# A recommendation tower on one core: ids spread by TensorE, the hot tables split over more tiles, grams cut into quarters

## The chip, the core and the metric

The kernel runs on one core of one Trainium2 chip. The metric is the device time of one execution in microseconds (us), with the data in the chip's memory at the start and the result there at the end. The median of three runs of the kernel before is 117.6 us.

The engines are named as in the profile: PE is TensorE, PEld its weight loads, DVE is VectorE, ACT is ScalarE, POOL is GpSimd and SP is SyncE, which here only issues transfers.

## The reference

512 samples have 26 ids each. Each id picks one row of 128 numbers from its own table. Twelve tables have 1000 rows; the others have 1250 to 125000. With the dense features this gives 27 vectors of 128 numbers per sample. The 351 dot products of all pairs of them, with the dense features, go through three layers.

```python
e = jnp.stack([tbl_0[ids[:, 0]], ..., tbl_25[ids[:, 25]]], axis=1)        # 512 x 26 x 128
combined = jnp.concatenate([dense[:, None, :], e], axis=1)                # 512 x 27 x 128
inter = jnp.einsum('bfd,bgd->bfg', combined, combined)[:, iu, ju]         # 351 pairs, iu < ju
h = jnp.concatenate([dense, inter, dense], axis=1)                        # 512 x 607
h = jnp.maximum(h @ W_top1 + b_top1, 0.0)                                 # 512
h = jnp.maximum(h @ W_top2 + b_top2, 0.0)                                 # 256
y = h @ W_top3                                                            # 1
```

## The kernel before, in words

The batch is four tiles of 128 samples. Everything between the rows and layer 1 needs the vectors transposed: 128 partitions are the 128 numbers of a vector, and the free dimension is sample by slot (`xT`, seen as `xs`).

There are two ways for a row to get there. **Cold** rows are gathered by an indirect transfer of POOL, one for each table and tile (L315, `rows`), and PE turns four of them at a time by transposes into a bank of `pA` (stage F, L448); ACT or DVE copies them to `xT` (L209). **Hot** rows come from whole tables of 1000 rows. Two hot tables make a duo, and each duo takes 8 steps of stage H, 48 steps in all. A step covers 125 rows of the two tables: DVE compares the ids, which stand in every partition (`idb`), with that partition's row number (L386, `onehot`), and PE multiplies the piece of the table by that one-hot matrix (L435). The table goes in as two parts of reduced precision, `tab_hi` (a cast on ACT, L332) and `tab_lo` (the rest, a subtraction on DVE, L377), so a step is four matmuls of as many columns as samples are wanted. Four steps make a half, which is what one transfer of `tab` and one `tab_hi` and `tab_lo` cover. A duo's sums are copied to `xT` by ACT or DVE (L197, L201).

`HOT` gives each hot table with the tile from which it is hot: nine serve all four tiles and three serve tiles 2 and 3. For the tiles ahead of that the table is gathered. So tiles 0 to 3 gather 17, 17, 14 and 14 tables, 62 gathers in all, which POOL issues one after the other in the order of the tiles. Steps of the first four duos have 1024 one-hot columns, those of the fifth 768 and of the sixth 512.

The ids reach all partitions by transfers: SP issues, ahead of each duo's table, one that reads the duo's ids from memory for each of 128 partitions (L267, 512 KB for 1024 ids).

After the rows of a tile, stage G makes the products of all pairs (L467: 256 matmuls of 32 rows by 28 columns, four samples a group; two halves, `pGG`), P turns them (L479), ACT and DVE pick the pairs (`zs`, L231, L238), Z turns those back (L492) to `zT` (L243), then come layer 1 (L507, 16 matmuls), layer 2 (L518, 8) and layer 3 (L527).

PE, ACT and DVE each run their share of one list, which is written by hand. Steps H0 to H39 come with the F stages that `BEHIND_STEP` names; then comes `PLAN`, in which `F2:1` is the third group of tile 1 and `1:0` layer 1 of tile 0. `A_USES` and `G_USES` count the uses of a bank along this list, and the waits follow from them. DVE makes one-hots three steps ahead of PE, in a ring of four. PE starts with 14 matmuls of the identity with itself (L532), whose result nobody reads.

Layer 1 and the grams share the banks of `pGG`, so in `PLAN` a half of layer 1 and a half of a gram take turns: `1:0 G0:1 2:0 G1:1 3:0`.

Of the kernel before, what the change touches and what calls it, by code (L numbers as in the profile page):

```python
# [16 lines left out]
HOT = tuple((f, 0) for f in (3, 5, 6, 10, 11, 12, 13, 16, 20)) + tuple((f, 2) for f in (21, 22, 25))  # L17
# [12 lines left out]
class Duo:  # L30


    def __init__(self, k):
        pair = HOT[2 * k:2 * k + 2][::-1]
        self.tables = tuple(f for f, _ in pair)
        self.first = tuple(first for _, first in pair)
        self.slot = NF - 2 - 2 * k
        self.col0 = tuple(P * first for first in self.first)
        self.width = tuple(B - c for c in self.col0)
        self.at = (0, self.width[0])  # L40
        self.cols = sum(self.width)
        self.copies = 1 if self.first[0] == self.first[1] else 2
        self.needed = min(self.first)
# [4 lines left out]
ID0 = [sum(d.cols for d in DUOS[:k]) for k in range(ND + 1)]  # L48
STEPS = ND * HC

# [20 lines left out]
TAB_RING, PART_RING, OH_RING = 5, 3, 4  # L71
OH_AHEAD = 3
WARM_UP = 14
# [3 lines left out]
BEHIND_STEP = {9: "F0:0", 14: "F1:0", 19: "F2:0", 24: "F3:0", 26: "F4:0", 31: "F0:1", 36: "F1:1"}  # L77
PLAIN = 40
PLAN = ("H40 H41 H42 H43 F2:1 G0:0 G1:0 H44 H45 P:0 F3:1 H46 Z:0 H47 F4:1 1:0 G0:1 2:0 G1:1 3:0 "
        "F0:2 P:1 F1:2 Z:1 F2:2 1:1 F3:2 G0:2 2:1 G1:2 3:1 F0:3 P:2 F1:3 Z:2 F2:3 1:2 F3:3 "  # L80
        "G0:3 2:2 G1:3 3:2 P:3 Z:3 1:3 2:3 3:3")
# [8 lines left out]
def schedule():  # L90
    for q in range(PLAIN):
        yield "H", 0, q
        yield from stages(BEHIND_STEP.get(q, ""))
    yield from stages(PLAN)

# [5 lines left out]
def uses(parts_of):  # L101

    out, count = {}, [0, 0]
    for what, t, n in schedule():
        for part, j in parts_of(what, n, sum(count)):
            out[what, t, part] = (j, count[j])
            count[j] += 1
# [4 lines left out]
A_USES = uses(lambda what, n, v: [(n, v % 2)] if what == "F" else [(0, v % 2), (1, (v + 1) % 2)] if what == "P" else [])  # L112
G_USES = uses(lambda what, n, v: [(n, n)] if what == "G" else [(0, 0), (1, 1)] if what == "1" else [])
# [15 lines left out]
def build(nc, ids_p, hot_ids, hot_tab, tables, dense_t, W1p, W1d, W2p, small, out):  # L129
# [3 lines left out]
    with ExitStack() as ctx:  # L133
# [13 lines left out]
        idb = sb("idb", [P, ID0[ND]], i32)  # L147
# [25 lines left out]
        pHot = [pGG, pZZ, pHH]  # L173
        pY = pZ[0][0:1, P:2 * P]

        s_idx, s_dT, s_zd, s_wd, s_wdd, s_w1, s_w2, s_sm = (sem("s_idx"), sem("s_dT"), sem("s_zd"), sem("s_wd"),
                                                            sem("s_wdd"), sem("s_w1"), sem("s_w2"), sem("s_sm"))
        s_idb = [sem(f"s_idb{k}") for k in range(ND)]
# [6 lines left out]
        g_full, g_free = [sem("g_full0"), sem("g_full1")], [sem("g_free0"), sem("g_free1")]  # L185
        s_first = sem("s_first")
# [5 lines left out]
        def evacuate_hot(eng, copy, k, which):  # L192
            d = DUOS[k]
            eng.wait_ge(s_step, HC * (k + 1))
            if d.copies == 1:
                t0 = d.first[0]
                copy(xs[:, t0:, :, d.slot:d.slot + 2],  # L197
                     pHot[k % 3][:, :].rearrange("p (f t c) -> p t c f", f=2, t=NT)[:, t0:, :, :]).then_inc(s_hot[k], 1)
            else:
                t0 = d.first[which]  # L200
                copy(xs[:, t0:, :, d.slot + which],  # L201
                     pHot[k % 3][:, which * 512 + d.col0[which]:(which + 1) * 512].rearrange("p (t c) -> p t c", c=P)
                     ).then_inc(s_hot[k], 1)
# [8 lines left out]
        def evacuate_gram(eng, copy, j, t):  # L212
            _, use = G_USES["G", t, j]
            eng.wait_ge(g_full[j], use + 1)
# [30 lines left out]

        def evacuate_layer1(eng, relu, j, t):
            _, use = G_USES["1", t, j]
            eng.wait_ge(g_full[j], use + 1)
            if t:
                eng.wait_ge(l2_full[1], t)  # L250
            for i in range(UH):
                n = j * UH + i
                last = relu(h1[:, n, :], pG[j][:, i * P:(i + 1) * P], sm[:, n:n + 1])
            last.then_inc(g_free[j], 1)
# [10 lines left out]
        def _(sp):  # L265
            def load_ids(k):
                sp.dma_start(idb[:, ID0[k]:ID0[k + 1]],  # L267
                             hot_ids[0, ID0[k]:ID0[k + 1]].partition_broadcast(P)).then_inc(s_idb[k], 16)

            def load_half(h):  # L270
                if h >= TAB_RING:
                    sp.wait_ge(s_lo, splits_of(h - TAB_RING)[-1] + 1)
                for i in splits_of(h):
                    _, c, e = SPLITS[i]
                    sp.dma_start(tab[:, h % TAB_RING, c:e, :, :], hot_tab[:, h, c:e, :, :]).then_inc(s_tab[i], 16)
# [8 lines left out]
            load_half(3)  # L284
            for k in range(2, ND):
                load_ids(k)
                load_half(2 * k)
                load_half(2 * k + 1)
                if k == 2:
                    sp.dma_start(wd[:, :, :], W1d[:, :, :]).then_inc(s_wd, 16)  # L290
                    sp.dma_start(zT[KP:P, :, :, :],
                                 dense_t.rearrange("(m i) b -> i m b", m=NM)).then_inc(s_zd, 16)
                if k == 3:
                    sp.dma_start(sm[:, :], small[:, :]).then_inc(s_sm, 16)
                    sp.dma_start(w1[0:KP, :, :], W1p[:, :, :]).then_inc(s_w1, 16)
                    sp.dma_start(w2[:, :, :], W2p[:, :, :]).then_inc(s_w2, 16)
# [23 lines left out]
        def _(act):  # L320
# [5 lines left out]
            def high_parts(h):  # L326
                for i in splits_of(h):
                    _, c, e = SPLITS[i]
                    act.wait_ge(s_tab[i], 16)
                    if h >= PART_RING:  # L330
                        act.wait_ge(s_step, HALF * (h - PART_RING + 1))
                    copy(tab_hi[:, h % PART_RING, c:e, :, :], tab[:, h % TAB_RING, c:e, :, :]).then_inc(s_hi, 1)  # L332
# [3 lines left out]
            high_parts(0)  # L336
            high_parts(1)
            for stage, t, n in schedule():
                if stage == "H":
                    if n % HALF == 0 and n // HALF + 2 < NHALF:  # L340
                        high_parts(n // HALF + 2)
                    if n == 5:
                        act.wait_ge(s_dT, 16)
                        copy(xs[:, :, :, 0], dT[:, :].rearrange("p (t c) -> p t c", t=NT)).then_inc(s_slot0, 1)
                    if n % HC == 1 and n > HC:
                        evacuate_hot(act, copy, n // HC - 1, 0)
                    if n == STEPS - 1:
                        evacuate_hot(act, copy, ND - 1, 0)
                elif stage == "F" and ((t, n) in ON_SCALAR or A_USES["F", t, n][0] == 0):
                    evacuate_features(act, copy, t, n)  # L350
                elif stage == "G" and n == 0:
# [5 lines left out]
                elif stage == "1":  # L357
# [3 lines left out]
                elif stage == "2":  # L361
                    evacuate_layer2(act, relu, 0, t)
                elif stage == "3":
# [4 lines left out]
        def _(dve):  # L368
# [11 lines left out]
            def one_hot(q):  # L380
                k, c = divmod(q, HC)
                if c == 0:
                    dve.wait_ge(s_idb[k], 16)
# [6 lines left out]
            dve.wait_ge(s_const, 1)  # L390
# [3 lines left out]
            for stage, t, n in schedule():  # L394
                if stage == "H":
# [6 lines left out]
                    if n % HC == 1 and n > HC and DUOS[n // HC - 1].copies == 2:  # L402
                        evacuate_hot(dve, copy, n // HC - 1, 1)
                    if n == 41:
# [4 lines left out]
                elif stage == "G" and n == 1:  # L409
# [5 lines left out]
                elif stage == "1":  # L415
# [3 lines left out]
                elif stage == "2":  # L419
# [3 lines left out]
        def _(pe):  # L423
            mm, tr = nc.tensor.matmul, nc.tensor.transpose

            def hot(q):
                k, c = divmod(q, HC)
                d = DUOS[k]
                if c == 0 and k >= 3:
# [171 lines left out]
```

## Time and profile before

| | |
|---|---|
| median of 3 runs | 117.6 us (117.05 to 118.56) |
| profiled execution: its time | 118.04 us |
| profiled execution: span from the first to the last instruction | 116.2 us |
| PE busy | 99.9 us (86%) |
| PE weight loads busy | 84.6 us (73%) |
| DVE busy | 59.4 us (51%) |
| ACT busy | 40.3 us (35%) |
| POOL busy | 63.4 us (55%) |
| moved by DMA | 16.02 MB |

The page cuts the span into 40 slices of 2.9 us. A digit is the busy share in tenths, and the last row is the traffic in each slice:

```profile
PE   4957999999999969988898999579888898885992
DVE  0019999999999499999233221223201332033020
POOL 2777877777777777777777777777700000000000
PEclk9997699999999999999999999999999999999999
DMA  2999999999999952221512122112110000000000
GB/s 73 190 384 391 391 391 344 269 365 266 241 345 380 383 192 58 61 51 45 138 49 73 45 51 66 52 45 73 48 28 0 6 6 0 6 0 6 0 0 1
```

PE is busy nearly throughout, but matmuls overlap and their ends are modelled, so a busy PE may still be slow; the distance from one start to the next is the better measure. DVE is full up to slice 19, the DMA engines up to slice 15 and POOL up to slice 28.

### The profile page before, as it was taken

How to read it: one execution, taken by the hardware profiler on the slowest of the kernel's cores; microseconds unless marked ns; L12 is line 12 of the kernel's file. 1: busy time of each engine (PE TensorE's matmuls, PEld its weight loads, DVE VectorE, ACT ScalarE, POOL GpSimd, SP SyncE). 2: the span in 40 equal slices, each digit the busy share in tenths (PEclk: the TensorE clock that was granted, in tenths of full speed). 3: DMA queues.
4: the chain of work that ended last, by engine and by line, in shares of the span. 5: the costliest groups of instructions: out<-in, count | busy, mean ns of one | idle time of the engine just before them, and what ended most of it. 6: DMA issues, size and time to landing. Idle time of an engine off the chain costs nothing.

```text
span 116.2 us, 3559 instructions
## 1 busy us (share of the span) xinstructions
PE 99.9 (86%) x1558; PEld 84.6 (73%) x1558; DVE 59.4 (51%) x107; ACT 40.3 (35%) x75; POOL 63.4 (55%) x69
## 2 busy tenths in 40 slices
PE   4957999999999969988898999579888898885992
PEld 4945778878888758767778889358787587863980
DVE  0019999999999499999233221223201332033020
ACT  5025357624830677820105313043211532123210
POOL 2777877777777777777777777777700000000000
PEclk9997699999999999999999999999999999999999
DMA  2999999999999952221512122112110000000000
GB/s 73 190 384 391 391 391 344 269 365 266 241 345 380 383 192 58 61 51 45 138 49 73 45 51 66 52 45 73 48 28 0 6 6 0 6 0 6 0 0 1
DMA packets 6049, 16.02 MB, mean 138 GB/s; under 512 B 1745, under 2 KB 2001, under 8 KB 5938
## 3 DMA queue, kind: packets, MB, share of 16 engines
q1 hardware_dynamic: 4050, 11.73, 31.1%
q0 software_dynamic: 1984, 4.07, 12.2%
q8 instruction: 12, 0.20, 0.7%
q14 instruction: 3, 0.02, 0.1%
HBM read 15.52 MB, written 0.00 MB: 134 GB/s over the span
## 4 chain that ended last, share of the span: by engine, by line
PE 70%; DVE 13%; issue 6%; DMA 5%; ACT 3%; SPq 1%; DVEq 0%
PE pGG L507 13%; PE pGG L435 13%; PE pGG L467 12%; PE pHH L435 8%; DVE onehot L386 8%; PE pZZ L518 7%; PE pZZ L435 6%; PE pA L448 5%; DMA tab<-in_hot_tab 5%; DVE tab_lo L377 3%; PE pA L479 2%; PE pZZ L492 2%; PE pZZ L527 2%; ACT xT L209 1%; DVE xT L201 1%
## 5 line engine op out<-in xcount | busy, mean ns | idle before, releaser
L315 POOL DMA_INDIRECT rows<-in_tbl,idx x62 | 62.6, 1009 | 20.0 <-issue 18.6
L386 DVE TENSOR_SCALAR onehot<-idb,row_of 128x1024 fp32r<-128x1024 int32 (+2 forms) x48 | 31.6, 710 | 0.0
L332 ACT CAST tab_hi<-tab 128x1024 fp32r<-128x1024 f32 (+2 forms) x14 | 13.0, 933 | 19.5 <-DMA tab<-in_hot_tab 18.3
L377 DVE TENSOR_TENSOR tab_lo<-tab,tab_hi 128x1024 fp32r<-128x1024 f32 (+2 forms) x14 | 14.9, 1066 | 9.0 <-ACT tab_hi L332 9.0
L467 PE MATMUL pGG<-xT 128*32 128x28 f32 x1024 | 13.8, 196 | 3.6 <-issue 1.3
L435 PE MATMUL pGG<-onehot,tab_hi 128*128 128x512 f32 x32 | 13.9, 435 | 3.0 <-DVE onehot L386 3.0
L467 PEld LDWEIGHTS pGG<-xT 128*32 128x32 f32 x1024 | 11.6, 109 | 6.2 <-issue 5.2
L507 PE MATMUL pGG<-zT,w 128*128 128x128 f32 x128 | 15.2, 277 | 0.9 <-ACT zT L243 0.6
L507 PEld LDWEIGHTS pGG<-zT,w 128*128 128x128 f32 x128 | 14.6, 192 | 1.8 <-ACT zT L243 1.4
L435 PE MATMUL pGG<-onehot,tab_lo 128*128 128x512 f32 x32 | 13.5, 422 | 0.0
L435 PE MATMUL pZZ<-onehot,tab_hi 128*128 128x512 f32 (+1 forms) x32 | 11.8, 380 | 0.2 <-DVE onehot L386 0.2
L448 PE MATMUL pA<-ident,rows 128*128 128x128 f32 x62 | 10.0, 277 | 1.9 <-issue 1.6
L435 PE MATMUL pZZ<-onehot,tab_lo 128*128 128x512 f32 (+1 forms) x32 | 11.5, 365 | 0.0
L435 PE MATMUL pHH<-onehot,tab_hi 128*128 128x512 f32 (+1 forms) x32 | 10.7, 349 | 0.4 <-DVE onehot L386 0.4
L209 ACT COPY xT<-pA 128x512 f32<-128x512 f32 (+1 forms) x12 | 7.8, 647 | 7.9 <-PE pA L448 7.9
L435 PEld LDWEIGHTS pGG<-onehot,tab_hi 128*128 128x128 f32 x32 | 6.5, 204 | 5.4 <-DVE tab_lo L377 3.5
L372 DVE TENSOR_SCALAR h<-pGG,sm 128x128 f32<-128x128 f32 x8 | 2.4, 347 | 15.4 <-PE pGG L507 15.4
L435 PE MATMUL pHH<-onehot,tab_lo 128*128 128x512 f32 (+1 forms) x32 | 10.3, 336 | 0.0
L448 PEld LDWEIGHTS pA<-ident,rows 128*128 128x128 f32 x62 | 7.3, 140 | 3.8 <-issue 2.1
L518 PE MATMUL pZZ<-h,w 128*128 128x128 f32 x64 | 8.2, 281 | 0.0
L219 ACT COPY gram<-pGG 128x448 f32<-128x448 f32 x4 | 2.1, 532 | 16.6 <-PE pGG L467 16.6
L518 PEld LDWEIGHTS pZZ<-h,w 128*128 128x128 f32 x64 | 7.5, 191 | 0.1
(41 smaller groups left out, 90.4 us busy)
## 6 DMA issues: line engine op xcount, KB each, us to landing
tab<-in_hot_tab SPq DMA_DIRECT2D x11, 512.0 KB, 12.5
idb<-in_hot_ids SPq DMA_DIRECT2D x4, 512.0 KB, 10.0
rows<-in_tbl,idx POOLq DMA_INDIRECT x62, 5.4
w<-in_W1p SPq DMA_DIRECT2D x1, 768.0 KB, 17.4
wd<-in_W1d SPq DMA_DIRECT2D x1, 512.0 KB, 11.8
w<-in_W2p SPq DMA_DIRECT2D x1, 512.0 KB, 18.7
idb<-in_hot_ids SPq DMA_DIRECT2D x1, 384.0 KB, 19.5
tab<-in_hot_tab SPq DMA_DIRECT2D x2, 128.0 KB, 6.0
```

The source lines that it names most:

```text
L209: copy(xs[:, t, :, COLD0 + i:COLD0 + i + count], pA[j][:, 0:count * P].rearrange("p (f c) -> p c f", f=count)).then_inc(a_free[j], 1)
L315: pool.indirect_dma_start(rows[:, ROW0[t] + i, :], None, tables[f], bass.IndirectOffsetOnAxis(ap=idx[:, t, f:f + 1], axis=0)).then_inc(s_r ...
L332: copy(tab_hi[:, h % PART_RING, c:e, :, :], tab[:, h % TAB_RING, c:e, :, :]).then_inc(s_hi, 1)
L372: return nc.vector.tensor_scalar(dst, src, bias, 0.0, ALU.add, ALU.max)
L377: nc.vector.tensor_tensor(tab_lo[:, h % PART_RING, c:e, :, :], tab[:, h % TAB_RING, c:e, :, :], tab_hi[:, h % PART_RING, c:e, :, :].bitcas ...
L386: nc.vector.tensor_scalar(onehot[:, q % OH_RING, 0:DUOS[k].cols], idb[:, ID0[k]:ID0[k + 1]], row_of[:, c:c + 1], None, ALU.is_equal).then_ ...
L435: last = mm(pHot[k % 3][:, i * 512 + d.col0[i]:(i + 1) * 512], buf[:, q // HALF % PART_RING, c % HALF, i, :], onehot[:, q % OH_RING, d.at[ ...
L448: last = tr(pA[j][:, f * P:(f + 1) * P], rows[:, ROW0[t] + i + f, :], ident[:, :])
L467: last = mm(pG[j][q * WIDE:(q + 1) * WIDE, i * NA:(i + 1) * NA], xT[:, t, c:c + WIDE], xT[:, t, c:c + NA], start=True, stop=True)
L479: last = tr(pA[j][:, i * P:(i + 1) * P], gram[:, n * NM:(n + 1) * NM, :].rearrange("p m g -> p (m g)"), ident[:, :])
L507: last = mm(pG[half][:, i * P:(i + 1) * P], w1[:, m, n * P:(n + 1) * P], zT[:, m, t, :], start=(m == 0), stop=(m == NM - 1))
L518: last = mm(pZ[n][:, 0:P], w2[:, k, n * P:(n + 1) * P], h1[:, k, :], start=(k == 0), stop=(k == H1 // P - 1))
```

## The change

- `HOT` now has six tables for all tiles, four for tiles 1 to 3 and two for tiles 2 and 3. One-hot columns of a step are 1024 in three duos, 768 in two and 512 in one. Tiles gather 20, 16, 14 and 14 tables: 64 gathers.
- The 26 rows of ids are loaded once (`idt`, 26 by 512) and cast (`idr`). A new stage I multiplies them by a column of the identity, spread over 128 columns, so that row `f` comes out in all partitions of a `pA` bank; ACT copies it to a ring of three buffers `idb`, now in floating point. For duo 0 DVE copies one of the two.
- Grams and layer 1 are cut into quarters (`PARTS` is 4), and layer 1 has banks of its own (`pHH`). Duos use banks by `DUO_BANKS`, so that the last three leave `pGG` free and the grams of tile 0 run between steps H29 and H36.
- `PLAN` sets a quarter of tile t's layer 1 ahead of a quarter of tile t+1's gram, layer 2 behind them, layer 3 behind the turned pairs of the next tile.
- The rings of `tab` go from 5 to 6, the transfers are issued in another order, and the 14 warm-up matmuls become 4 and, behind the first stage I, 6.

```diff
-HOT = tuple((f, 0) for f in (3, 5, 6, 10, 11, 12, 13, 16, 20)) + tuple((f, 2) for f in (21, 22, 25))
+HOT = (tuple((f, 0) for f in (3, 5, 6, 10, 11, 12)) + tuple((f, 1) for f in (13, 16, 20, 21))
+       + tuple((f, 2) for f in (22, 25)))
...
+DUO_BANKS = (0, 1, 2, 1, 2, 1)
...
-TAB_RING, PART_RING, OH_RING = 5, 3, 4
+TAB_RING, PART_RING, OH_RING, IDB_RING = 6, 3, 4, 3
 OH_AHEAD = 3
-WARM_UP = 14
+WARM_UP = (4, 6)
...
+BEHIND_STEP = {2: "I:1", 6: "F0:0", 10: "I:2", 11: "F1:0", 16: "F2:0", 18: "I:3", 21: "F3:0"}
...
-PLAN = ("H40 H41 H42 H43 F2:1 G0:0 G1:0 H44 H45 P:0 F3:1 H46 Z:0 H47 F4:1 1:0 G0:1 2:0 G1:1 3:0 "
...
+PLAN = ("H24 H25 I:4 H26 H27 F4:0 H28 H29 G0:0 H30 H31 G1:0 H32 H33 G2:0 F0:1 H34 I:5 H35 G3:0 H36 F1:1 H37 H38 H39 "
+        "H40 H41 H42 H43 H44 H45 H46 H47 P:0 F2:1 F3:1 Z:0 F0:2 "
...
+        def evacuate_ids(eng, copy, k, part):
+            d = DUOS[k]
+            j, use = A_USES["I", k, part]
+            eng.wait_ge(a_full[j], use + 1)
+            if k >= IDB_RING:
+                eng.wait_ge(s_oh, HC * (k - IDB_RING + 1))
+            copy(idb[:, k % IDB_RING, d.at[part]:d.at[part] + d.width[part]],
+                 pA[j][:, 0:d.width[part]]).then_inc(a_free[j], 1)
...
             sp.dma_start(idx[:, :, :], ids_p[:, :, :]).then_inc(s_idx, 16)
-            load_ids(0)
-            load_half(0)
-            load_half(1)
-            load_ids(1)
-            load_half(2)
+            sp.dma_start(idt[:, :], ids_t[:, :]).then_inc(s_idt, 16)
+            for h in range(TAB_RING):
+                load_half(h)
...
+            dve.wait_ge(s_const, 3)
+            copy(ident_r[:, :], ident[0:NS, 0:NS]).then_inc(s_idr, 1)
+            dve.wait_ge(s_idt, 16)
+            copy(idr[:, :], idt[:, :]).then_inc(s_idr, 1)
+            evacuate_ids(dve, copy, 0, 1)
...
-                nc.vector.tensor_scalar(onehot[:, q % OH_RING, 0:DUOS[k].cols], idb[:, ID0[k]:ID0[k + 1]],
+                nc.vector.tensor_scalar(onehot[:, q % OH_RING, 0:DUOS[k].cols], idb[:, k % IDB_RING, 0:DUOS[k].cols],
                                         row_of[:, c:c + 1], None, ALU.is_equal).then_inc(s_oh, 1)
...
+            def ids_to_partitions(k):
+                if k == 0:
+                    pe.wait_ge(s_idr, 2)
+                d = DUOS[k]
+                for part, f in enumerate(d.tables):
+                    j, use = A_USES["I", k, part]
+                    if use:
+                        pe.wait_ge(a_free[j], use)
+                    mm(pA[j][:, 0:d.width[part]], ident_r[:, f:f + 1].to_broadcast([NS, P]),
+                       idr[:, d.col0[part]:], start=True, stop=True).then_inc(a_full[j], 1)
```

PE's own order shows the moves. In its rows, as in all below, `L` is the line of the kernel that the row belongs to, then come the operation, output and inputs, and `x` the count. This is the start of PE's program, first of before, then of the change:

```order
L532 MATMUL pA<-ident 128x128 x14
L435 MATMUL pGG<-onehot,tab_hi 128x512
L435 MATMUL pGG<-onehot,tab_lo 128x512
```

```order
L569 MATMUL pHH<-ident 128x128 x4
L466 MATMUL pA<-idr,ident_r 128x512 x2
L573 MATMUL pHH<-ident 128x128 x6
L452 MATMUL pGG<-onehot,tab_hi 128x512
L452 MATMUL pGG<-onehot,tab_lo 128x512
```

The spreading of the ids stands ahead of the first step, with warm-up on both sides. The second place is the gram of tile 0: before, it came behind step H43, on columns of the sixth duo (256 a matmul):

```order
L435 MATMUL pHH<-onehot,tab_lo 128x256
L448 MATMUL pA<-ident,rows 128x128 x4
L467 MATMUL pGG<-xT 32x28 x128
L435 MATMUL pHH<-onehot,tab_hi 128x256
```

In the change it stands in pieces between steps of the fourth and fifth duo (384 columns a matmul):

```order
L452 MATMUL pZZ<-onehot,tab_lo 128x384
L496 MATMUL pGG<-xT 32x28 x32
L452 MATMUL pHH<-onehot,tab_hi 128x384
...
L452 MATMUL pHH<-onehot,tab_lo 128x384
L496 MATMUL pGG<-xT 32x28 x32
L476 MATMUL pA<-ident,rows 128x128 x4
```

The gram moved from the end of the hot steps to their middle. The third place is layer 1 of tile 2 with the gram of tile 3, before:

```order
L507 MATMUL pGG<-zT,w 128x128 x16
L448 MATMUL pA<-ident,rows 128x128 x2
L467 MATMUL pGG<-xT 32x28 x64
L518 MATMUL pZZ<-h,w 128x128 x8
L467 MATMUL pGG<-xT 32x28 x64
L527 MATMUL pZZ<-h,sm 1x128 x2
```

And in the change:

```order
L543 MATMUL pHH<-zT,w 128x128 x12
L476 MATMUL pA<-ident,rows 128x128 x6
L543 MATMUL pHH<-zT,w 128x128 x4
L496 MATMUL pGG<-xT 32x28 x32
L555 MATMUL pZZ<-h,w 128x128 x2
L496 MATMUL pGG<-xT 32x28 x32
L555 MATMUL pZZ<-h,w 128x128 x2
```

The last rows of tile 3 (the six transposes) now come inside layer 1 of tile 2, and the gram waits for them.

## Rows read from the trace of the kernel before

**Rows 1.** Chain that ended last, in order: start us, us, what
```profile
1.67 6.06 DMA tab<-in_hot_tab
...
20.66 0.44 PE pA L448 x4
...
64.44 3.81 PE pGG L507 x32
...
78.54 0.61 PE pZZ L492 x4
...
79.71 3.82 PE pGG L507 x32
...
89.92 0.45 PE pZZ L527 x4
...
100.46 1.98 PE pZZ L518 x16
...
107.55 3.81 PE pGG L507 x32
...
```

**Rows 2.** Timeline of DVE to 31 us: start, us, engine, line, what
```profile
8.26 0.42 DVE L377 TENSOR_TENSOR tab_lo<-tab,tab_hi 128x256 fp32r<-128x256 f32 x1 [7.37 <-ACT tab_hi L332]
...
15.86 2.85 DVE L386 TENSOR_SCALAR onehot<-idb,row_of 128x1024 fp32r<-128x1024 int32 x4
...
26.44 1.20 DVE L377 TENSOR_TENSOR tab_lo<-tab,tab_hi 128x1024 fp32r<-128x1024 f32 x1
...
30.34 1.21 DVE L377 TENSOR_TENSOR tab_lo<-tab,tab_hi 128x1024 fp32r<-128x1024 f32 x1
```

**Rows 3.** Timeline of PE: H6, H24, two fifth-duo steps, two sixth-duo steps
```profile
16.79 0.47 PE L435 MATMUL pGG<-onehot,tab_hi 128*128 128x512 f32 x1
...
34.71 0.39 PE L435 MATMUL pGG<-onehot,tab_hi 128*128 128x512 f32 x1
...
44.91 0.28 PE L435 MATMUL pZZ<-onehot,tab_hi 128*128 128x256 f32 x1
...
45.61 0.28 PE L435 MATMUL pZZ<-onehot,tab_hi 128*128 128x256 f32 x1
...
50.71 0.28 PE L435 MATMUL pHH<-onehot,tab_hi 128*128 128x256 f32 x1
...
51.19 0.28 PE L435 MATMUL pHH<-onehot,tab_hi 128*128 128x256 f32 x1
```

**Rows 4.** Windows of PE: stretch, length, busy (count), granted clock, DMA share, GB/s
```profile
10.30:13.40 3.10, 3.10 (x9) 0.50 1.02 381
13.40:53.00 39.60, 38.10 (x190) 1.00 0.80 257
```

**Rows 5.** Timeline: grams of tile 0 and 3, pairs of tile 3, layers
```profile
54.36 5.27 PE L467 MATMUL pGG<-xT 128*32 128x28 f32 x256 [0.48 <-DVE xT L201]
...
99.18 1.28 PE L467 MATMUL pGG<-xT 128*32 128x28 f32 x128 [0.90 <-issue]
...
104.71 0.95 PE L479 MATMUL pA<-ident,gram 128*128 128x128 f32 x7 [0.40 <-issue]
```

**Rows 6.** Timeline of POOL: gathers 1 and 62
```profile
2.99 1.10 POOL L315 DMA_INDIRECT rows<-in_tbl,idx  x1 [1.42 <-DMA idx<-in_ids_p]
...
83.22 0.94 POOL L315 DMA_INDIRECT rows<-in_tbl,idx  x1 [0.30 <-issue]
```

**Rows 7.** Windows of POOL, gathers alone: stretch, length, busy (count), clock, DMA, GB/s
```profile
12.00:42.00 30.00, 23.14 (x23) 0.97 1.02 335
56.00:82.00 26.00, 19.60 (x22) 1.00 0.25 64
```

**Rows 8.** Gathers from issue to landing, 50 to 84 us
```profile
DMA to landing us min/median/max: 2.5/2.6/3.5
```

**Rows 9.** Groups by line and shape: busy us, mean ns, idle before
```profile
L209 ACT COPY xT<-pA 128x512 f32<-128x512 f32 x11 | 7.3, 668 | 7.9 <-PE pA L448 7.9
```

**Rows 10.** DMA issues of the page: KB each, us to landing
```profile
idx<-in_ids_p SPq DMA_DIRECT2D x1, 52.0 KB, 2.0
```

More of the change, by code:

```diff
@@ L41, in __init__ @@
         self.cols = sum(self.width)
-        self.copies = 1 if self.first[0] == self.first[1] else 2
-        self.needed = min(self.first)
+        self.needed = self.first[0]
+        assert self.first[0] == self.first[1]
 DUOS = [Duo(k) for k in range(NH // 2)]
 ND = len(DUOS)
-ID0 = [sum(d.cols for d in DUOS[:k]) for k in range(ND + 1)]
 STEPS = ND * HC
+DUO_BANKS = (0, 1, 2, 1, 2, 1)
+BEFORE = [max([i for i in range(k) if DUO_BANKS[i] == DUO_BANKS[k]], default=None) for k in range(ND)]
 NM = 4
@@ L104, in uses @@
     for what, t, n in schedule():
-        for part, j in parts_of(what, n, sum(count)):
+        for part, j in parts_of(what, t, n, sum(count)):
             out[what, t, part] = (j, count[j])
@@ L190, in build, with evacuate_hot @@
         s_out = sem("s_out")
-        def evacuate_hot(eng, copy, k, which):
+        def evacuate_hot(eng, copy, k):
             d = DUOS[k]
+            t0 = d.needed
             eng.wait_ge(s_step, HC * (k + 1))
[L195 to L203, printed above, removed]
+            copy(xs[:, t0:, :, d.slot:d.slot + 2],
+                 pHot[k][:, :].rearrange("p (f t c) -> p t c f", f=2, t=NT)[:, t0:, :, :]).then_inc(s_hot[k], 1)
         def evacuate_features(eng, copy, t, n):
@@ L345, in _ @@
                     if n % HC == 1 and n > HC:
-                        evacuate_hot(act, copy, n // HC - 1, 0)
+                        evacuate_hot(act, copy, n // HC - 1)
                     if n == STEPS - 1:
-                        evacuate_hot(act, copy, ND - 1, 0)
+                        evacuate_hot(act, copy, ND - 1)
+                elif stage == "I" and t:
+                    for part in range(2):
+                        evacuate_ids(act, copy, t, part)
                 elif stage == "F" and ((t, n) in ON_SCALAR or A_USES["F", t, n][0] == 0):
                     evacuate_features(act, copy, t, n)
-                elif stage == "G" and n == 0:
+                elif stage == "G" and n == PARTS // 2 - 1:
                     evacuate_gram(act, copy, 0, t)
@@ L401, in _ @@
                         low_part(splits_of(n // HALF + 2)[0])
-                    if n % HC == 1 and n > HC and DUOS[n // HC - 1].copies == 2:
-                        evacuate_hot(dve, copy, n // HC - 1, 1)
-                    if n == 41:
+                    if n == 33:
                         dve.wait_ge(s_wd, 16)
@@ L428, in hot @@
                 d = DUOS[k]
-                if c == 0 and k >= 3:
-                    pe.wait_ge(s_hot[k - 3], DUOS[k - 3].copies)
+                if c == 0 and BEFORE[k] is not None:
+                    pe.wait_ge(s_hot[BEFORE[k]], 1)
                 pe.wait_ge(s_lo, splits_before(q))
@@ L487, in pairs_to_partitions @@
                 if t:
[L488 to L489 removed]
+                    for j in range(2):
+                        pe.wait_ge(l2_free[j], t)
+                else:
+                    pe.wait_ge(s_hot[5], 1)
                 for j in range(2):
@@ new lines, in layer2 @@
+            def layer2(t, part):
+                half, n = divmod(part, H2 // P)
+                if t == 0 and part == 0:
+                    pe.wait_ge(s_w2, 16)
+                if n == 0:
+                    pe.wait_ge(h_free[half], t + 1)
+                for k in range(half * UH, (half + 1) * UH):
+                    last = mm(pZ[n][:, 0:P], w2[:, k, n * P:(n + 1) * P], h1[:, k, :],
+                              start=(k == 0), stop=(k == H1 // P - 1))
+                if half:
+                    last.then_inc(l2_full[n], 1)
```

212 lines of the change are left out of this document (106 added, 106 removed), and 4 rows, old and new, of the table PLAN.

## The prediction, made before the changed kernel was run

> **What bounds the kernel now.** I read the share of busy time first, and it does not decide: PE is busy to the end. The chain of waits says more. It begins with a transfer of the first piece of table, 6.06 us from issue to landing, behind the 512 KB of spread ids [rows 1]; everything up to the first one-hot waits for it. The timeline of DVE then shows no idle time for a long stretch: `tab_lo` of the first piece starts at 8.26, and a half (one subtraction, four one-hots) repeats every 3.90 us, from 26.44 to 30.34 [rows 2]. PE's step H6 starts at 16.79, just when its one-hot is there (two of the four that start at 15.86 take 0.71 each, behind one of the former group), so up to H6 the kernel is bound by DVE and by when DVE starts [rows 2, 3]. From H6 to H24 PE needs 17.92 us for 18 steps and three groups of transposes: PE is the bound by a little [rows 3]. The clock was at its lower level of 1.2 GHz from 10.3 to 13.4, behind 2 us in which PE had nothing to do, and at 2.4 GHz afterwards [rows 4]. The low stretch cost little, as DVE was the bound. Then come the narrower steps, and 5.27 us for the gram of tile 0, where 128 matmuls of tile 3 take 1.28 us, so a whole gram needs 2.56 [rows 5]. POOL's gathers, 62 of them, end near 84, ahead of need [rows 6].
>
> **The sum: the start.** The ids' 512 KB no longer stand ahead of the table. The first small transfer lands 2.0 us after issue [rows 10]; the next, `idt`, is issued at about 1.2 and should land by 3.4, the first table piece by 4.3. The cast of `idt`, two matmuls of 512 columns at the lower clock (0.45 each, twice the 0.23 of one at 2.4 GHz) and a copy of 512 columns (0.67 [rows 9]) put `tab_lo` of the first piece at 5.3 instead of 8.26. DVE's chain from there to H6 took 8.53 us and is the same work: H6 at 13.85, **2.95 us earlier**. PE's six warm-ups between need 2.5 at the lower clock and end near 7.2; H0 was then ready at 6.5, so they cost H0 0.7, but not H6. Bounds: nothing gained if `idt` lands as late as the table piece did (a gain of 0.4, as that copy work follows), 3.5 if it lands sooner.
>
> **H6 to H24.** 17.92 us as before, plus one more group of transposes (0.44 [rows 1]), the ids of duo 2 (two matmuls of 0.23 and 0.08 for the switch, 0.54) and of duo 3 (384 columns each, 0.43): 19.3 us, H24 at 33.15 instead of 34.71. DVE needs 3.90 a half, 17.6 us, which hides beside it. ACT takes the id copies; it has room (35% busy).
>
> **H24 to H47.** Before, these were 8 steps of 1024, 8 of 768 and 8 of 512 columns. Now 16 of 768 at 0.70 (44.91 to 45.61) and 8 of 512 at 0.48 (50.71 to 51.19) [rows 3]: 11.2 + 3.8. In between stand three groups of transposes (1.3), two more sets of ids (0.75) and the gram of tile 0 in four pieces: 0.64 each by the rate of tile 3 and 0.08 for the switch, 2.9. The bounds of the four are 2.6 and 5.3 [rows 5]; I take the low side, because a piece is 128 instructions with its weight loads and two wide steps follow, in which new instructions can come. The sum is 20.0, and I add 0.8 for waits that two engines this close to each other leave. DVE has 4 subtractions, 21 one-hots and 2 us of copies: 17 us, hidden. H47 ends at 54.0.
>
> On that slow gram: the rows show it at twice the time of the later ones [rows 5]. The Trainium skill (Runtime: NRT & Kernel Launch, Instruction fetch mechanics) says instructions come in blocks of 256 and that crossing a block is mostly hidden. By that rule the cutting into quarters would win nothing and the four pieces would cost 5.3, the sum 2.3 us more; I go by the difference between the rows.
>
> **The tail.** P, two groups of transposes, Z and one more group follow; from the row of Z to that of layer 1 it took 1.17 (78.54 to 79.71 [rows 1]), and ahead of Z stand P (seven transposes at 0.11) and ACT's copies: 3.4 us. Layer 1 of tile 0 starts at 57.4 instead of 64.44. Each later period is layer 1 3.81, a gram in four pieces 2.9, layer 2 1.98 [rows 1], 8.7 together, and the turn between tiles: P, transposes, layer 3 (0.45), Z and 1.17, which makes 3.65 and 3.2 for the first two, and 2.84 for the last (104.71 to 107.55 [rows 1, 5]). Before, the three periods took 43.11 together (64.44 to 107.55 [rows 1]). Layer 1 of tile 1 starts at 69.7, of tile 2 at 81.6.
>
> Here a new wait appears. The last group of rows is now needed inside layer 1 of tile 2, at 81.6 + 2.9 + 0.44 = 84.9. Two gathers more are issued. Before, the 62nd went out at 83.22 [rows 6], and at 1.25 apart that makes the 64th 85.7. In the first part they stood 1.30 apart, while the DMA engines were full, and 1.25 with them nearly idle (23 in 30 us, 22 in 26 [rows 7]). The spread ids were 2.7 MB, the new transfers are 0.2. With 2.5 MB less to move I take 2 us off: 83.7, landing 2.5 later [rows 8] at 86.2. **PE waits 1.3 us.** Behind it, in line: transposes 0.25, the last quarter of layer 1 0.95, gram 2.9, layer 2 1.98, turn 2.84, and from the last layer 1 to the end 8.65 as before (107.55 to 116.2). 86.2 + 17.6 = 103.8 us of span.
>
> The profiled execution took 118.04 for a span of 116.2; the sum gives 105.6 for it, and the median of the runs was 0.4 lower. **I forecast 105.3 us**, with a range of its own of 103 to 107.
>
> **The rivals.**
> 1. *The gathers keep their pace.* What spaces them early may not be the DMA load but DVE, since the one-hots run in that same stretch. Then the 64th lands at 85.7 + 2.5 = 88.2, 2 us later, and the end follows one for one: 107.3. For it: the slow gathers and the one-hots end at about the same time as the traffic, so the rows cannot separate the two. The Trainium skill (SBUF — State Buffer, SBUF: two separate sides) has this rule: while DVE runs in a mode that uses both ports, GpSimd cannot write descriptors. By that rule this rival's time is the right one. Chance 0.2.
> 2. *The start is not won and the grams stay slow.* `idt` lands with the early gathers' crowd (gain 0.4, 2.5 us lost), the pieces of the gram run at the rate of the gram of tile 0 (2.3 us more). H47 ends 4.8 later, and the gathers are then no limit. Without the wait of 1.3 the span was 102.5; so it is 107.3 and the time 108.8, or 109.5 with some more from the later grams. Chance 0.15.
> 3. *The one-hots lose their rate: slower than before.* The ids are now fp32, not int32, and no row shows a one-hot from fp32. A one-hot of 1024 takes 0.71; the subtraction over 1024 elements, from fp32, 1.13 to 1.21 [rows 2]. With one-hots at 1.28, halfway between that and twice 0.71, and less in proportion for the narrow ones, DVE needs 51 us for them (24, 16 of three quarters and 8 of half the size), 14 for the subtractions and 2 for copies, from 5.3 on. H47 ends near 73, 19 later: 123 us. It decides from 1.16 us a one-hot on, where the time would be that of before. Against it: element size and memory are the same. Chance 0.04.
> 4. *No wait for rows at all*, all pieces at their low bound: 103 or below. Chance 0.06.
> 5. *The change does not do what it says*, grams or ids held by a wait that I missed, so that the tail keeps its periods: it wins only in the start and by the hot steps, 5 to 7 us, 111 to 113. Chance 0.05.
>
> **How the numbers follow.** The forecast has 0.5. The range 103 to 109.5 holds it with rivals 1 and 2, about 8 in 10. A measurement of this kernel tells 2% from no change, 115.2 and 120.0. Below 115.2 are all cases but the third and a part of what I have not thought of: faster 0.93, within 2% 0.03, slower 0.04.
>
> **What would show each step.** In the profile after: `tab_lo` of the first piece at about 5.3 and H6 at 13.9; one-hots of 1024 at 0.71 apart; H24 at 33; pieces of the first gram at 0.64 each, without pauses called issue; H47's end at 54; layer 1 at 57.4, 69.7 and 81.6; and ahead of the last transposes a wait for rows, with the 64th gather issued near 83.7. The forecast falls if DVE stays the bound beyond H24, or if the wait for rows is over 3 us. Were PE's clock at its lower level for long behind H6, each microsecond of work there would cost another.

## The result

The changed kernel takes 112.6 us, the median of its runs, against 117.7 for the kernel before. The ratio is 0.948, with a 95% interval of 0.937 to 0.960, and 0.956 (0.946 to 0.965) in a second set. The forecast was 105.3 with a range of 103.0 to 109.5. Faster was right, but the gain is 5 us where 12 were forecast, and 112.6 lies outside the range. Two of the four executions, one of 138.42 us at a mean granted clock of 0.67 and one of 113.28, are slow ones and left out of the ratio.

The profiled execution after took 111.38 us, with a span of 109.6. From its page, the busy shares and the slices of 2.7 us:

```profile
PE 101.4 (93%) x1564; PEld 85.4 (78%) x1564; DVE 60.2 (55%) x109; ACT 44.4 (41%) x85; POOL 65.6 (60%) x71
...
PEclk9999999999999999999999999999999999999999
DMA  1899999999998222251111212113122110000000
```

PE is busy 93% instead of 86%, with 1.5 us more of work. The clock row reads 9 in every slice, where [rows 4] showed 3 us at the lower level of 1.2 GHz. For the start the row can't be trusted: two id matmuls of 512 columns take 1.22 us at 3.63 and 0.72 at 10.50, so by these lengths PE was still at the lower level in the first microseconds. The DMA engines are full up to slice 13, about 35 us; before they were up to some 40.

The chain of waits after, in the columns of [rows 1]: start, length, what.

```profile
34.88 1.39 PE pZZ L452 x8
...
40.24 0.58 PE pGG L496 x44
40.82 0.02 issue
40.84 0.33 PE pGG L496 x8
41.17 1.61 PE pZZ L452 x8
...
53.03 3.94 PE pZZ L452 x32
...
60.66 1.13 PE pHH L543 x8
61.79 0.67 PE pGG L496 x50
...
68.36 1.98 PE pZZ L555 x16
...
74.38 1.13 PE pHH L543 x8
...
87.45 2.92 PE pHH L543 x24
90.37 0.66 PE pA L476 x6
...
96.27 0.48 issue
...
100.88 3.81 PE pHH L543 x32
```

The chain lies on PE almost without a break from step H6 on; breaks with nothing named last 0.5 us at most, and one of them, the 0.48 at 96.27, lies inside the gram of tile 3. Layer 1 of the four tiles starts at 60.66, 74.38, 87.45 and 100.88. Before, the first and last of these were at 64.44 and 107.55 [rows 1]. Side by side:

| point | before | forecast | after |
|---|---|---|---|
| first `tab_lo` | 8.26 | 5.3 | 5.49 |
| step H6 | 16.79 | 13.85 | 14.71 |
| step H24 | 34.71 | 33.15 | 34.72 |
| end of H47 | | 54.0 | 56.98 |
| layer 1 of tile 0 | 64.44 | 57.4 | 60.66 |
| of tile 1 | 79.71 | 69.7 | 74.38 |
| of tile 2 | 94.25 | 81.6 | 87.45 |
| of tile 3 | 107.55 | 95.1 | 100.88 |
| end of the span | 116.2 | 103.8 | 109.6 |

The early start is won and then lost: PE reaches H24 no sooner than before. The lag behind the forecast is 1.6 us at H24, 3.0 at the end of H47, 3.3 at the first layer 1 and 4.7, 5.9 and 5.8 at the next three, and no single wait in the profile names it.

### The profile page after: what moved, and what is told of

The parts are those of the page before. It is cut to its first block, busy times and chain, and to the rows that moved or that the text cites. A ratio compares the mean times of both kernels' runs of the same rounds, so it can differ in the third digit from the quotient of the medians.

```text
span 109.6 us, 3590 instructions
## 1 busy us (share of the span) xinstructions
PE 101.4 (93%) x1564; PEld 85.4 (78%) x1564; DVE 60.2 (55%) x109; ACT 44.4 (41%) x85; POOL 65.6 (60%) x71
## 4 chain that ended last, share of the span: by engine, by line
PE 79%; DMA 5%; DVE 4%; ACT 4%; issue 3%; SPq 2%
PE pZZ L452 16%; PE pHH L543 15%; PE pHH L452 13%; PE pGG L496 12%; PE pZZ L555 8%; PE pA L476 7%; DMA tab<-in_hot_tab 5%; PE pA L466 2%; PE pHH L564 2%; DVE onehot L401 2%; PE pGG L452 2%; DVE tab_lo L390 2%; PE pZZ L524 2%; PE pA L509 1%; SPq L282 1%
## 5 line engine op out<-in xcount | busy, mean ns | idle before, releaser
L401 DVE TENSOR_SCALAR onehot<-idb,row_of 128x1024 fp32r<-128x1024 f32 (+2 forms) x48 | 31.2, 683 | 2.7 <-PE pHH L452 1.7
L543 PE MATMUL pHH<-zT,w 128*128 128x128 f32 x128 | 16.9, 282 | 1.4 <-ACT zT L249 1.2
L543 PEld LDWEIGHTS pHH<-zT,w 128*128 128x128 f32 x128 | 15.1, 192 | 2.4 <-ACT zT L249 1.8
L452 PE MATMUL pZZ<-onehot,tab_hi 128*128 128x512 f32 (+2 forms) x48 | 16.1, 349 | 0.0
L452 PE MATMUL pZZ<-onehot,tab_lo 128*128 128x512 f32 (+2 forms) x48 | 15.6, 337 | 0.0
L385 DVE TENSOR_SCALAR h<-pHH,sm 128x128 f32<-128x128 f32 x8 | 2.4, 346 | 18.0 <-PE pHH L543 18.0
L452 PEld LDWEIGHTS pZZ<-onehot,tab_hi 128*128 128x128 f32 x48 | 9.1, 189 | 1.3 <-issue 0.6
L452 PEld LDWEIGHTS pZZ<-onehot,tab_lo 128*128 128x128 f32 x48 | 9.1, 189 | 0.6
L216 DVE COPY xT<-pA 128x512 f32<-128x512 f32 x6 | 4.2, 693 | 7.3 <-PE pA L476 7.2
L452 PE MATMUL pGG<-onehot,tab_hi 128*128 128x512 f32 x16 | 6.9, 433 | 0.5 <-DVE onehot L401 0.5
```

The lines of the kernel that those rows point to most:

```text
L216: copy(xs[:, t, :, COLD0 + i:COLD0 + i + count], pA[j][:, 0:count * P].rearrange("p (f c) -> p c f", f=count)).then_inc(a_free[j], 1)
L385: return nc.vector.tensor_scalar(dst, src, bias, 0.0, ALU.add, ALU.max)
L452: last = mm(pHot[k][:, i * 512 + d.col0[i]:(i + 1) * 512], buf[:, q // HALF % PART_RING, c % HALF, i, :], onehot[:, q % OH_RING, d.at[i]:d ...
L543: last = mm(pH[half][:, sub * P:(sub + 1) * P], w1[:, m, n * P:(n + 1) * P], zT[:, m, t, :], start=(m == 0), stop=(m == NM - 1))
```

## The experiments

All variants are of the changed kernel. I first held that changes between kinds of matmuls cost PE time (theory A), with the supply of instructions to PE as the rival (theory B).

**The changed kernel again**, beside its variants.

> The changed kernel once more, as the measure for the variants beside it. 0.948 of the kernel before, as in its first runs, about 112 us, with a span near 109.6 us.

Measured: 0.9555 (0.9461 to 0.965), median 111.96, span 110.0. Layer 1 of the tiles starts at 60.32, 74.56, 87.87 and 101.34.

**The tail in halves.**

```diff
-L0:0 G0:1 L1:0 G1:1 L2:0 G2:1 L3:0 G3:1
+L0:0 L1:0 G0:1 G1:1 L2:0 L3:0 G2:1 G3:1
```

> In the tail the gram and layer 1 take turns in halves (two turns a tile) instead of quarters (four). Theory A, each change between kinds of matmuls costs PE about 0.15 us: 4 changes fewer in each of two tiles and some in the third, so 1.2 to 1.8 us less than the changed kernel. Theory B, a gram in longer runs is slowed by the supply of instructions, as the gram of tile 0 was in the kernel before (5.27 us against 2.56): no gain, or up to 1.5 us a tile lost.

Measured: a median of 114.45 us beside 111.96. There is no ratio with an interval: one of six executions took 112.13 us, the others 114.4 to 115.5. The profiled one took 114.41. Its chain of waits:

```profile
61.23 2.02 PE pHH L543 x16
...
68.75 2.20 PE pZZ L555 x16
...
92.34 1.02 PE pGG L496 x70
93.36 2.32 issue
95.68 0.54 PE pGG L496 x18
```

From layer 1 to layer 2 of tile 0 it takes 7.52 us against 7.70 in quarters: a change of kinds costs little. But in the gram of tile 3 PE stands still for 2.32 us, for nothing that the profile names. That fits B, not A. What moves in that time is in the view of the DMA queues for 93.36 to 95.68 us, where the columns are packets, MB and share:

```profile
DMA packets 1, 0.02 MB, mean 7 GB/s; under 512 B 0, under 2 KB 0, under 8 KB 0
q8 instruction: 1, 0.02, 2.4%
```

The only packet is one of the queue that brings instructions. It starts at 93.37 and has landed at 94.24; PE goes on 1.44 us later.

**The tail whole.**

```diff
-L0:0 G0:1 L1:0 G1:1 L2:0 G2:1 L3:0 G3:1
+L0:0 L1:0 L2:0 L3:0 G0:1 G1:1 G2:1 G3:1
```

> In the tail layer 1 whole, then the gram whole, then layer 2. Theory A: 6 changes fewer in each tile, 2.5 to 3 us less than the changed kernel. Theory B: the gram of 512 instructions in one run takes 3.5 to 5.3 us instead of the 3.1 in four pieces, 1 to 5 us more than the changed kernel in all.

Measured: 0.9639 (0.9502 to 0.9775), median 115.52. The ratio rests on the two fastest of six executions, 112.59 and 113.57; the profiled one took 116.03. PE's timeline, where the columns are start, length, engine, line and what, with the idle time ahead in brackets:

```profile
61.15 3.81 PE L543 MATMUL pHH<-zT,w 128*128 128x128 f32 x32 [0.22 <-ACT zT L249]
64.89 4.04 PE L496 MATMUL pGG<-xT 128*32 128x28 f32 x256
68.86 1.38 PE L555 MATMUL pZZ<-h,w 128*128 128x128 f32 x10
```

Uncut, layer 1 takes the 3.81 of my sum. The gram takes 4.0, not the 2.56 from which I had worked. The two later grams also hold pauses of 1.38 and 2.20 us. A had said 2.5 to 3 us less than the changed kernel, and no execution came below 112.59 us: theory A falls.

**The gram of tile 0 whole.**

```diff
-H28 H29 G0:0 H30 H31 G1:0 H32 H33 G2:0 F0:1 H34 I:5 H35 G3:0 H36
+H28 H29 H30 H31 H32 H33 F0:1 H34 I:5 H35 G0:0 G1:0 G2:0 G3:0 H36
```

> The gram of tile 0 in one run behind step H35 instead of four pieces behind H29 to H35. Theory A: 3 pieces fewer, each with 0.4 us beyond its own matmuls: 1.0 to 1.2 us less. Theory B: 5.3 us as in the kernel before instead of 4.1 with what surrounds the pieces, so 1.2 us more, or less of it if the waiting one-hots allow.

Measured: 0.9947 (0.9901 to 0.9993), median 117.1. Nearly the whole gain is gone: 5 us by the medians, 4.6 by the ratios, where B had said 1.2. PE's timeline:

```profile
45.93 1.54 PE L496 MATMUL pGG<-xT 128*32 128x28 f32 x129
49.10 1.82 PE L496 MATMUL pGG<-xT 128*32 128x28 f32 x127 [1.63 <-issue]
52.67 0.34 PE L452 MATMUL pHH<-onehot,tab_hi 128*128 128x384 f32 x1 [1.74 <-issue]
```

128 matmuls, a pause of 1.63, 128 matmuls, a pause of 1.74. The second stretch begins 3.17 after the first, and the next step 3.57 after that. With its weight load each matmul is two instructions, so this is 256 instructions in 3.2 to 3.6 us. The Trainium skill (Runtime: NRT & Kernel Launch, Instruction fetch mechanics) says that instructions come in blocks of 256. This trace agrees on the block. What the Trainium skill adds there, that crossing a block is mostly hidden, fits the wide steps of this trace, where no such pause shows, but not its runs of short matmuls, where the pauses are 1.63 and 1.74 us.

The pauses are not the whole loss. The gram takes 6.67 us from 46.00 to the next step, against some 4.3 in pieces (see below), and behind it the granted clock falls. The columns of the next row are those of [rows 4], with the busy time of PE, PEld, DVE, ACT and POOL:

```profile
53.10:56.40 3.30, 3.30 (x14) 3.21 (x13) 0.91 (x3) 0.66 (x1) 2.39 (x4) 0.50 0.16 45
```

In it, four transposes take 0.85 us instead of 0.44 and twelve matmuls of 384 columns 2.99 instead of 2.09, so the lower level costs another 1.3 us or more. The rest is a wait for DVE ahead of H35. The clock fell in the same way behind the 2.32 us of tail in halves (0.50 from 95.5 to 98.8) and the 2.20 us of tail whole (0.50 from 100.5 to 103.8).

Where the pauses lie settles it. Windows from the start of the span into or to the end of a pause, first of the changed kernel, then of tail whole, of tail in halves with the shift that the next experiment makes, and of the kernel before. The columns are length, then busy time and count of PE and PEld, DVE, ACT, POOL, clock, DMA share and GB/s:

```profile
0.00:96.28 96.28, 91.93 (x1458) 77.30 (x1458) 57.26 (x99) 41.86 (x75) 65.59 (x71) 1.00 0.47 139
```

```profile
0.00:96.90 96.90, 89.65 (x1458) 75.40 (x1458) 57.18 (x99) 41.72 (x74) 66.17 (x71) 1.00 0.47 139
```

```profile
0.00:105.20 105.20, 99.07 (x1458) 85.70 (x1458) 57.15 (x99) 41.41 (x74) 66.25 (x71) 1.00 0.43 128
```

```profile
0.00:74.20 74.20, 67.33 (x829) 56.16 (x829) 49.68 (x77) 29.77 (x41) 55.79 (x61) 0.98 0.65 206
```

The first three kernels, with different orders, all pause when PE has done 1458 matmuls, by the records of the profile. The count of 829 comes back too: in the kernel before, in tail whole, and with the shift. Over all kernels the longer pauses are at 329, 456, 829, 952, 1080, 1207, 1330 and 1458, to within one: steps of 122 to 128, or a multiple of that. The 1.57 us of "issue" in the kernel before, ahead of its first transposes of tile 2, was one of them.

The instruction queue ties these pauses to the fetching. The page of the changed kernel has it with its packets, MB and share:

```profile
q8 instruction: 12, 0.20, 0.8%
```

That is 16 KB a packet, 12 of them for 1564 matmuls and 1564 weight loads, 256 instructions or so for each. The packets have times in the kept traces. One of them lands 1.3 to 1.5 us before the end of each of the longer pauses: at 47.63 and 51.28 for those that end at 49.10 and 52.67 here, at 97.56 for 99.04 in tail whole, at 74.31 for 75.76 in the kernel before.

**A shifted program.** Tail in halves, with 28 one-column matmuls for the 4 warm-ups.

```diff
-            for _ in range(WARM_UP[0]):
-                mm(pH[0][:, 0:P], ident[:, :], ident[:, :], start=True, stop=True)
+            for _ in range(28):
+                mm(pH[0][:, 0:1], ident[:, :], ident[:, 0:1], start=True, stop=True)
```

> The tail in halves once more, but the four warm-up matmuls at the start are replaced by 28 of one column: 24 matmuls more, which the profile shows as 48 matmul records and 48 weight loads. The pause of 2.32 us in the gram of tile 3 came when PE had done 1330 matmul records. If it is the border of a block of instructions, it comes at about 1330 again by count, and so 48 matmuls earlier in the program, at another place of it; its length then follows from what fills the block before. If it belongs to that place in the program (a wait that the profile does not name), it stays inside the first half of the gram of tile 3, at 1378 by count.

Measured: 1.038 (1.031 to 1.045), median 121.9. The 28 small matmuls took 12.11 us (56 records of 0.216), which I had not foreseen, and delayed everything. The time therefore says nothing, but the counts do. Tail in halves paused at 1330. Shifted, it pauses for 0.76, 1.09 and 1.53 us at 829, 1207 and 1458, and not at 1330. I had expected about 1330 again, or 1378, and it is neither. But all three are of the same set as in the other kernels, though the program now has 48 matmul records more ahead of them, and the instruction queue has 13 packets instead of 12. The pause belongs to the count, not to a place in the program; which of the counts shows one depends on what ran before it.

**The gram of tile 0 in eight pieces.**

```diff
-H28 H29 G0:0 H30 H31 G1:0 H32 H33 G2:0 F0:1 H34 I:5 H35 G3:0 H36
+H28 G0:0 H29 G1:0 H30 G2:0 H31 G3:0 H32 G4:0 H33 G5:0 F0:1 H34 G6:0 I:5 H35 G7:0 H36
```

> The gram of tile 0 in eight pieces between steps instead of four; the other grams keep their quarters. Each piece costs PE something beyond its share of the gram. If that is 0.4 us, as read from 1.14 us for a quarter against 0.64 to 0.8, four pieces more make 1.6 us. If what makes a quarter slow is the rate at which PE gets its instructions, the pieces share the same sum and the time is the same within 0.4 us.

Measured: 0.9556 (0.9502 to 0.961), as the changed kernel. From the ids of the fifth duo to layer 1 of tile 0 it takes 24.83 us (36.37 to 61.20) instead of 24.39 (36.27 to 60.66), and 0.24 of that is a wait for a copy. More pieces cost at most half a microsecond.

**Grams of 8 columns.**

```diff
-                        last = mm(pG[j][q * WIDE:(q + 1) * WIDE, (g - j * GB) * NA:(g - j * GB + 1) * NA],
-                                  xT[:, t, c:c + WIDE], xT[:, t, c:c + NA],
+                        last = mm(pG[j][q * WIDE:(q + 1) * WIDE, (g - j * GB) * NA:(g - j * GB) * NA + 8],
+                                  xT[:, t, c:c + WIDE], xT[:, t, c:c + 8],
```

> Every matmul of the grams has 8 columns instead of 28, with the same number of matmuls and weight loads, so most of the pairs are not computed. If the grams are bound by instructions, the time stays as in the changed kernel, within 0.5 us. If they are bound by columns, a gram of 3.3 us loses up to two thirds: 2 us a tile, 7 to 8 us in all.

Measured: 0.9482 (0.9408 to 0.9557), as the changed kernel. Its chain:

```profile
60.40 1.10 PE pHH L543 x8
61.51 0.64 PE pGG L496 x54
...
68.00 1.98 PE pZZ L555 x16
```

The same 7.6 us for layer 1 with a gram. With less than a third of the columns nothing is saved: the grams are bound by the number of their matmuls and weight loads. In its gram of tile 3 PE even pauses for 1.35 and 1.29 us, at 1330 and 1458.

**The load order.** SP waits for the second half of table before it issues the third.

```diff
             for h in range(TAB_RING):
                 load_half(h)
+                if h == 1:
+                    sp.wait_ge(s_tab[splits_of(1)[-1]], 16)
```

> SP waits until the table's second half (the first whole one of 512 KB) has landed before it issues the third and later ones. If that half landed at 9.03 us because the transfers issued behind it share the DMA engines, it lands near 5.5 to 6, DVE has no gap before its subtraction, and step H6 comes 0.6 us earlier (14.1 instead of 14.7); the whole gains 0.5 us or so, since PE is the bound from there. If something else held it (the gathers), nothing changes.

Measured: 0.9534 (0.9446 to 0.9622), no different. ACT casts that half at 7.42. In the first profile of the changed kernel it did so at 9.05, and in the second, with the order unchanged, at 7.07. The late half in the first is thus a matter of one execution. It is not what holds H6: H6 starts at 14.71 in the first, at 14.51 in the second and, with the wait, at 15.10, and H24 at 34.72, 34.38 and 34.98. The rows of the second, of DVE and PE:

```profile
13.07 1.52 DVE L401 TENSOR_SCALAR onehot<-idb,row_of 128x1024 fp32r<-128x1024 f32 x2
14.51 0.39 PE L452 MATMUL pGG<-onehot,tab_hi 128*128 128x512 f32 x1
```

The first of the two one-hots is that of H6, there at about 13.8 as forecast. PE was not free: in that execution the chain lies on PE with hardly a break from the first warm-up at 1.62 to H6 and beyond.

**All ids by transfers.**

```diff
-            sp.dma_start(idt[:, :], ids_t[:, :]).then_inc(s_idt, 16)
+            load_ids(0)
             for h in range(TAB_RING):
                 load_half(h)
+                if h % 2:
+                    load_ids(h // 2 + 1)
...
-                elif stage == "I":
-                    ids_to_partitions(t)
```

> The ids come by transfers again, as in the kernel before; all else is as in the changed kernel. The start theory (the 512 KB of ids ahead of the table cost 2.8 us until the first subtraction): the first one comes near 8.3 and step H6 near 16.8, 2 us later than in the changed kernel. Against that PE is rid of five sets of id matmuls at 0.67 to 0.86 each, 3.8 us in all. Net by these terms: 1 to 2 us faster than the changed kernel. The rival, that the DMA load late in the hot steps holds the tables again as it did before (5.87 us of ACT's waiting), says 1 to 2 us slower.

Measured: 0.9468 (0.9363 to 0.9573), the same as the changed kernel within the intervals; the 1 to 2 us of gain that I had expected don't show. The first subtraction is at 8.01, near the 8.3 expected. So spreading ids by matmuls is worth nothing here on balance, to within 1 us: it starts the steps 2.5 us sooner and gives PE more to do for it.

**Only the first duo's ids by matmuls.**

```diff
+                if h in (1, 3):
+                    load_ids(h // 2 + 1)
...
-                elif stage == "I" and t:
-                    for part in range(2):
-                        evacuate_ids(act, copy, t, part)
```

> Only the ids of duo 0 are spread by matmuls; those of duos 1 to 5 come by transfers, which are not due before 15 us. It keeps the early start (first subtraction near 5.5) and rids PE of five sets of id matmuls, 0.67 to 0.86 us each, 3.8 in all. If those matmuls are what takes back the early start, step H24 comes near 33 instead of 34.9 and the whole is 2 to 3.5 us faster than the changed kernel, less what the wait for the last gathered rows (landing near 88.5) then takes. If the transfers of ids hold the table as in the kernel before, it is no faster.

Measured: 0.9516 (0.946 to 0.9571), median 111.93, no faster than the changed kernel in its other sets, so the expected 2 to 3.5 us miss. Its chain:

```profile
33.46 2.78 PE pZZ L465 x16
...
58.20 1.13 PE pHH L556 x8
...
75.12 0.79 issue
...
95.13 0.90 issue
...
100.08 3.81 PE pHH L556 x32
```

H24 comes 1.3 us sooner and layer 1 of tile 0 2.5 us sooner. By the last layer 1, 0.8 of that is left. One pause of 0.79 is new and another is 0.90 instead of 0.48. These take back 1.2 of the 1.7 us; for the rest I have no row. Here a head start ahead of the grams was in part paid back to the supply of instructions; this is read from one execution.

**Eight hot tables for all tiles**, with the grams of tile 0 behind H34 to H38.

```diff
-HOT = (tuple((f, 0) for f in (3, 5, 6, 10, 11, 12)) + tuple((f, 1) for f in (13, 16, 20, 21))
+HOT = (tuple((f, 0) for f in (3, 5, 6, 10, 11, 12, 13, 16)) + tuple((f, 1) for f in (20, 21))
```

> Eight hot tables for all tiles, two for tiles 1 to 3, two for tiles 2 and 3: 62 gathers, and the fourth duo has 1024 columns a step again, so PE has 8 steps at 0.92 instead of 0.70 and its ids cost 0.1 more. The pieces of the gram of tile 0 stand behind H34 to H38, since they now need the fourth duo. By the columns 1.8 us slower than the changed kernel; if PE has slack in those steps, less.

Measured: 0.9688 (0.9625 to 0.9751), median 113.9 against 112.1 to 112.6 for the changed kernel in other sets. The new split, with the earlier place that it allows for the grams of tile 0, is worth about 1.5 us, near what its columns say.

**Grams cut and moved, little else**: the same eight tables, and all ids by transfers.

> Ids by transfers and eight hot tables for all tiles: of the change mostly the moved and cut grams are left, with layer 1 in its own banks and the new tail. Ids by transfers made no difference in time when all else was as changed, so by the sum of parts this is about 1.8 us slower than the changed kernel and 4 us faster than the kernel before (0.965 of it). If the parts help one another through the DMA load, it is nearer to the kernel before.

Measured: 0.9674 (0.9608 to 0.974), median 114.2. So about 3.7 of the 5 us come from the grams, their place among the steps, the new tail and what else was changed with them (banks, load order, warm-up), the rest from the split of the tables, and nothing that can be measured from the ids.

## Why the prediction was wrong, step by step

- **The start: half right, with the bound wrong.** The first `tab_lo` was at 5.49 (5.3 forecast). H6 came at 14.71 instead of 13.85. A half of table landed late in that execution, but without that H6 came at 14.51, its one-hot ready at 13.8. The forecast took DVE as the bound up to H6; it was PE, with warm-ups, ids and steps in one unbroken row, and the set of ids of duo 1, which stands ahead of H6 and costs 0.86, was in no term. The six warm-up matmuls behind the first ids take 2.86 us of that row, and no run shows what they are worth.
- **H6 to H24: undersized.** The forecast was 19.3, it took 20.0. I had priced a set of ids by the columns of the matmuls, 0.54 and 0.43. In the chain a set of 512 takes 0.65, and the step behind it 1.13 instead of 0.92: 0.86 in all, and 0.75 for 384 columns. That PE was the bound here was forecast. So the early start ended here. The five sets behind the first come to some 3.8 us by this price. The two variants of the ids show somewhat less: without all sets it is 43.25 us from H6 to layer 1 of tile 0 instead of 45.81, where four sets make 3.0, and with the first set alone it is 49.95 from H0 (8.25) instead of 52.62, where five make 3.8.
- **H24 to H47: undersized, with a value too near the low bound.** The sum was 20.0 and 0.8 for waits; it took 22.3 without any wait. The four pieces of gram cost some 4.3 instead of 2.9 (1.14 for the first: 0.93 from 40.24 to 41.17, and 0.21 on the steps behind), the two sets of ids 1.4 instead of 0.75, and the last eight steps 3.94 instead of 3.8.
- **The tail: the step that failed most.** I took the rate of a gram, 128 matmuls in 1.28 us, from a row that starts behind 0.90 us of idle time [rows 5]; I take it that instructions had piled up in that wait. The kernel before had the right row as well, without a wait ahead:

```profile
68.18 1.83 PE L467 MATMUL pGG<-xT 128*32 128x28 f32 x128
69.93 2.05 PE L518 MATMUL pZZ<-h,w 128*128 128x128 f32 x16
```

  That is 1.75 for 128, so 3.5 for a gram instead of 2.56. In tail whole a gram in one piece takes 4.0. Layer 1 with a gram in quarters took 7.70 from 60.66 to 68.36, where I had 3.81 + 2.9 = 6.7: the term of the gram with its switches, 2.9 in the forecast, measures 3.9. With three such periods, and turns between tiles of 4.04, 3.42 and 2.99 instead of 3.65, 3.2 and 2.84, this is nearly 4 us.
- **Why pieces: right.** I had held that a slow gram is one that runs out of instructions, and that cutting helps. The gram of tile 0 in one piece costs 4 to 5 us more, in part by the clock. The size I had from it was wrong, as the low side of my bounds is a rate that PE does not hold.
- **The wait for rows: it did not come.** PE was 5.5 us later than forecast at the last transposes (90.37), and the rows were there. The 64th gather went out at 86.06, not 83.7. That is the pace of rival 1: with less to move the gathers were no quicker. The cause that rival 1 gave, the one-hots, is not borne out, though. These are rows of the kernel before, the last one a window with the columns of PE, PEld, DVE, ACT and POOL:

```profile
43.47 0.95 POOL L315 DMA_INDIRECT rows<-in_tbl,idx  x1 [0.30 <-issue]
49.72 0.98 POOL L315 DMA_INDIRECT rows<-in_tbl,idx  x1 [0.30 <-issue]
43.00:52.00 9.00, 8.65 (x53) 7.00 (x51) 9.00 (x13) 5.29 (x6) 6.87 (x8) 1.00 0.23 58
```

  Between these two stand four more, all 1.25 apart, the pace of the late gathers, while DVE works without a break on subtractions and one-hots and the DMA engines are at 0.23. That speaks against the one-hots and for the DMA load as the cause of the early pace; the change still had 35 us of full load. But a few gathers of either kernel take 1.2 to 1.6 us between 47 and 56 us, when that load is low, and what holds them stays open.
- **The one-hots** kept their rate: 2.86 for four of 1024 in the timeline of DVE, so rival 3 falls.

In one line: 103.8 + 0.9 (start) + 2.1 (steps) + 0.3 (the first turn) + 3.8 (tail) - 1.3 (no wait) = 109.6. The forecast failed by the size of these terms, first that of the gram between other work; the order of the work and what it waits for were, from H6 on, as forecast except for the wait for rows.

Open is what sets the rate within a block, some 15 ns for a matmul with its load in the gram of tail whole (4.04 us for 256), against 10 ns behind a wait [rows 5]. It isn't columns. Whether it is the issue of instructions or the weight loads, no run here tells.

## What to carry to other kernels

Take the duration of a group of many small matmuls only from a place where the engine did not wait just before; behind a wait it is too good. For such groups count instructions, not columns, and set them between wide matmuls, so that PE does not use up 256 instructions in less time than the next 256 take to come, 3.2 to 3.6 us here. When an engine is the bound, work moved to it to start sooner is paid in full: price its neighbours too, not just its own row.

## What the runs showed of the hardware

- PE pauses at fixed counts of instructions when they are short ones: in the gram of tile 0 in one piece 256 instructions came every 3.2 to 3.6 us while PE used them up in 1.5 to 1.8, and the pause was the difference. A packet of 16 KB on the instruction queue landed 1.3 to 1.5 us before each of the longer pauses ended.
- Behind pauses of 1.6 to 2.3 us in which PE stood still the granted clock was 0.50 for 3.4 us (the gram of tile 0 in one piece, tail in halves, tail whole).
- 28 fp32 matmuls of one column with full weights took 12.11 us at the start of the program, 0.216 for each of 56 records, about the same as with 128 columns at the start of the kernel before (28 records in 5.81 us).
- A change between kinds of matmuls as such costs little: eight pieces of a gram instead of four added at most 0.5 us.
- A set of two id matmuls of 512 columns and 26 rows took 0.65 us and slowed the next step by 0.2, where two matmuls of 512 columns and 128 rows take 0.46 in a row.
